# Attention's opening: rows ahead of weights, and the first batch's steps chunk by chunk with stacks loaded by halves

## What was changed

The weight tables `cos`, `sin` and `W_O` are loaded behind all other weights and have a semaphore of their own. VectorE splits the weights behind the normalization of batch 0's rows, and `W_O` at tick 20 of batch 0's projections. TensorE waits for the split weights only before the first product that uses them. Batch 0's steps run by chunk (chunk 0 of all four groups, then chunk 1); the other batches' by group, as before. Batch 0's stacks are loaded in two halves of 512 columns, each when its half is in scratch: group 0 alone, then groups 1 to 3 in one set of 12 transfers.

```diff
+    by_chunk = [(g, c, j) for c in range(CHUNKS) for g in range(GROUPS) for j in range(4 * c + 4)]
+    by_group = [(g, c, j) for g in range(GROUPS) for c in range(CHUNKS) for j in range(4 * c + 4)]
+    def steps_of(b):
+        return by_chunk if b == 0 else by_group
...
-                             (raw_kv[64:128, 0], w_dram["W_UK"]), (raw_kv[64:128, 1], w_dram["W_UV"]),
-                             (raw_o, w_dram["W_O"].rearrange("(k p) n -> p k n", p=P)),
-                             (cos[:], consts_dram["cos"]), (sin[:], consts_dram["sin"])):
+                             (raw_kv[64:128, 0], w_dram["W_UK"]), (raw_kv[64:128, 1], w_dram["W_UV"])):
                 sp.dma_start(dst, src).then_inc(weights_in, 16)
             sp.wait_ge(cleared, 1)
             sp.dma_start(raw_kr[:, :, 0:dr], w_dram["W_KR"].rearrange("(k p) n -> p k n", p=P)).then_inc(weights_in, 16)
+            for dst, src in ((cos[:], consts_dram["cos"]), (sin[:], consts_dram["sin"]),
+                             (raw_o, w_dram["W_O"].rearrange("(k p) n -> p k n", p=P))):
+                sp.dma_start(dst, src).then_inc(tables_in, 16)
...
+            def load_first_stacks(half):
+                sp.wait_ge(scratch_written, 16 * SCRATCH_DMAS * (half + 1))
+                cols = slice(512 * half, 512 * half + 512)
+                stack(0, 0, 1, cols, first_stacked[half][0])
+                stack(0, 1, GROUPS - 1, cols, first_stacked[half][1])
...
+                if after == 0:
+                    load_first_stacks(0)
                 if 0 <= before:
                     store_rows(before, 1)
                 if after < BATCH:
                     write_scratch(after, 1)
+                if after == 0:
+                    load_first_stacks(1)
+                if 0 < after < BATCH:
                     sp.wait_ge(scratch_written, 16 * SCRATCH_DMAS * 2 * (after + 1))
                     for g in range(GROUPS):
                         load_stacks(after, g)
...
+                if (w, t) == (-2, 44):
+                    split_weights()
+                if (w, t) == (-1, 20):
+                    split_output_weights()
...
             pe.wait_ge(ident_in, 16)
-            pe.wait_ge(weights_ready, 3)
...
+                if (kind, b, half) == ("KR", 0, 0):
+                    pe.wait_ge(weights_ready, 3)
...
-                if u == 0 and (c, j) == (0, 0):
-                    pe.wait_ge(stacked[g], 16 * STACK_DMAS * (b + 1))
+                if u == 0 and j == 0 and b == 0:
+                    pe.wait_ge(first_stacked[c][min(g, 1)], 16 * STACK_DMAS)
+                if u == 0 and (c, j) == (0, 0) and b > 0:
+                    pe.wait_ge(stacked[g], 16 * STACK_DMAS * b)
...
             for tick in TICKS:
+                if tick == 0:
+                    pe.wait_ge(weights_ready, 5)
```

More of the change, by code:

```diff
@@ L172, in attention @@
     SCRATCH_DMAS = 6
-    steps = [(g, c, j) for g in range(GROUPS) for c in range(CHUNKS) for j in range(4 * c + 4)]
-    STEPS = len(steps)
+    by_chunk = [(g, c, j) for c in range(CHUNKS) for g in range(GROUPS) for j in range(4 * c + 4)]
+    by_group = [(g, c, j) for g in range(GROUPS) for c in range(CHUNKS) for j in range(4 * c + 4)]
+    STEPS = len(by_group)
     ACCS = GROUPS * CHUNKS
@@ L181, in attention, with accs_of, step_of, last_step @@
     ALL_ACCS = BATCH * ACCS
-    last_step = [max(s for s in range(STEPS) if steps[s][:2] == divmod(ci, CHUNKS)) for ci in range(ACCS)]
+    def steps_of(b):
+        return by_chunk if b == 0 else by_group
+    def accs_of(b):
+        return [(g, c) for g, c, j in steps_of(b) if j == 0]
+    def step_of(s):
+        return steps_of(s // STEPS)[s % STEPS]
+    def last_step(b, g, c):
+        return b * STEPS + max(s for s in range(STEPS) if steps_of(b)[s][:2] == (g, c))
     def last_tick(gci):
-        return (gci // ACCS) * STEPS + last_step[gci % ACCS]
+        return last_step(gci // ACCS, *accs_of(gci // ACCS)[gci % ACCS])
     PROJECTION = {3: ("XT", 0, 0), 4: ("XT", 0, 1), 7: ("KR", 0, 0), 8: ("LAT", 0, 0), 11: ("QR", 0, 0), 12: ("QR", 0, 1),
@@ L277, in attention @@
         weights_in = sem("weights_in")
+        tables_in = sem("tables_in")
         ident_in = sem("ident_in")
@@ L294, in attention @@
         stacked = [sem(f"stacked{g}") for g in range(GROUPS)]
+        first_stacked = [[sem(f"first_stacked{half}{i}") for i in range(2)] for half in range(2)]
         scores_ready = sem("scores_ready")
@@ L315, in attention @@
         block = ctx.enter_context(nc.Block())
-        N_WEIGHTS = 14
+        N_WEIGHTS = 11
         POOL_STEPS_HALF = 5
@@ L334, in _ @@
             sp.dma_start(raw_kr[:, :, 0:dr], w_dram["W_KR"].rearrange("(k p) n -> p k n", p=P)).then_inc(weights_in, 16)
+            for dst, src in ((cos[:], consts_dram["cos"]), (sin[:], consts_dram["sin"]),
+                             (raw_o, w_dram["W_O"].rearrange("(k p) n -> p k n", p=P))):
+                sp.dma_start(dst, src).then_inc(tables_in, 16)
             def write_scratch(b, half):
                 cols = slice(512 * half, 512 * half + 512)
-                if b >= 2:
+                if b == 2:
+                    for i in range(2):
+                        sp.wait_ge(first_stacked[0][i], 16 * STACK_DMAS)
+                        sp.wait_ge(first_stacked[1][i], 16 * STACK_DMAS)
+                if b > 2:
                     for g in range(GROUPS):
-                        sp.wait_ge(stacked[g], 16 * STACK_DMAS * (b - 1))
+                        sp.wait_ge(stacked[g], 16 * STACK_DMAS * (b - 2))
                 sp.wait_ge(pool_step, POOL_STEPS_HALF * (2 * b + half + 1))
@@ L349, in write_scratch, with stack @@
                                      kq_parts[:, f, part, :, :]).then_inc(scratch_written, 16)
[L351 to L355, removed]
+            def stack(b, first, count, cols, done):
+                hs = slice(4 * first, 4 * (first + count))
                 for f, (dst, order) in enumerate(((k_stack, K_ORDER), (q_stack, Q_ORDER))):
@@ L358, in load_stacks @@
                         row = i * (dh + dr)
-                        sp.dma_start(dst[row:row + dh, hs, :],
-                                     heads_dram[b % 2, f, part, 64 * g:64 * g + 64, :].rearrange("(h r) n -> r h n", r=dh)).then_inc(stacked[g], 16)
+                        sp.dma_start(dst[row:row + dh, hs, cols],
+                                     heads_dram[b % 2, f, part, 64 * first:64 * (first + count), cols].rearrange("(h r) n -> r h n", r=dh)).then_inc(done, 16)
                 for i, part in enumerate(K_ORDER):
                     row = i * (dh + dr) + dh
-                    sp.dma_start(k_stack[row:row + dr, hs, :],
-                                 k_rope_dram[b % 2, part].unsqueeze(1).to_broadcast([dr, 4, SEQ])).then_inc(stacked[g], 16)
+                    src = k_rope_dram[b % 2, part, :, cols]
+                    sp.dma_start(k_stack[row:row + dr, hs, cols],
+                                 src.unsqueeze(1).to_broadcast([dr, 4 * count, cols.stop - cols.start])).then_inc(done, 16)
                 for i, part in enumerate(Q_ORDER):
                     row = i * (dh + dr) + dh
-                    sp.dma_start(q_stack[row:row + dr, hs, :],
-                                 q_rope_dram[b % 2, part, 32 * g:32 * g + 32, :].rearrange("(h r) n -> r h n", r=dr)).then_inc(stacked[g], 16)
+                    sp.dma_start(q_stack[row:row + dr, hs, cols],
+                                 q_rope_dram[b % 2, part, 32 * first:32 * (first + count), cols].rearrange("(h r) n -> r h n", r=dr)).then_inc(done, 16)
+            def load_first_stacks(half):
[3 more added lines that the diff above has]
+                stack(0, 1, GROUPS - 1, cols, first_stacked[half][1])
+            def load_stacks(b, g):
+                sp.wait_ge(scores_ready, 2 * (last_step(b - 1, g, CHUNKS - 1) + 1))
+                stack(b, g, 1, slice(0, SEQ), stacked[g])
             def load_residual(b, half):
@@ L533, in exponentials @@
             def exponentials(s, u):
-                g, c, j = steps[s % STEPS]
+                g, c, j = step_of(s)
                 q0 = 128 * max(0, j - 4 * c)
@@ L563, in _ @@
             dve.memset(psum[:, ACC_BANK:ACC_BANK + 2, :], 0.0).then_inc(acc_cleared, 1)
[L564 to L584, removed]
             steps_made = [0]
@@ L591, in then_wait, with split_weights, split_output_weights @@
                 dve.wait_ge(dve_step, steps_made[0])
+            def split_weights():
+                dve.wait_ge(weights_in, 16 * N_WEIGHTS)
+                for i in range(2):
+                    dve.tensor_copy(raw_qr[:, 1, :, i:dr:2], raw_qr[:, 0, :, 1 - i:dr:2])
+                    last = dve.tensor_copy(raw_kr[:, :, 32 + i:32 + dr:2], raw_kr[:, :, 1 - i:dr:2])
+                last.then_inc(weights_ready, 1)
+                dve.wait_ge(weights_ready, 1)
+                shares = ((w_latent[:, 0], w_latent[:, 1], raw_latent, 1.0), (w_kr[:, 0], w_kr[:, 1], raw_kr, 1.0),
```

(34 more changed lines are left out.)

## What the kernel has to compute

```python
def _L0_attn_ref(x, W_DQ, W_UQ, W_QR, W_DKV, W_UK, W_UV, W_KR, W_O):
    c_q = x @ W_DQ
    Qc = (c_q @ W_UQ).reshape(B, S, N_HEADS, D_H).transpose(0, 2, 1, 3)
    Qr = rope((c_q @ W_QR).reshape(B, S, N_HEADS, D_HR).transpose(0, 2, 1, 3))
    c_kv = x @ W_DKV
    Kc = (c_kv @ W_UK).reshape(B, S, N_HEADS, D_H).transpose(0, 2, 1, 3)
    Kr = jnp.broadcast_to(rope((x @ W_KR)[:, None, :, :]), (B, N_HEADS, S, D_HR))
    V = (c_kv @ W_UV).reshape(B, S, N_HEADS, D_H).transpose(0, 2, 1, 3)
    scores = jnp.einsum('bhqd,bhkd->bhqk', concat(Qc, Qr), concat(Kc, Kr))
    scores = where(causal, clip(scores, -80, 80), -inf)
    weights = softmax(scores / sqrt(24))
    attn = jnp.einsum('bhqk,bhkd->bhqd', weights, V)
    return attn.transpose(0, 2, 1, 3).reshape(B, S, 256) @ W_O

x = x + _layernorm(attn(_layernorm(x)))
x = x + _layernorm(ffn(_layernorm(x)))
```

## Where the time went without the edit

| | before |
|---|---|
| time, median of 3 runs | 2677.35 us (2676.53 to 2677.79) |
| time of the profiled execution | 2677.32 us |
| its span | 2675.5 us |
| granted TensorE clock, mean | 0.959 |
| TensorE matmul busy | 2456.4 us (92%) |
| VectorE busy | 2247.7 us (84%) |
| ScalarE busy | 1887.4 us (71%) |
| GpSimd busy | 636.5 us (24%) |

### Profiler output for the unedited kernel

The page is one execution under the profiler, slowest core; times in us unless marked ns, Lnnn a source line. Parts: engine busy times, 40 slices in busy tenths (PEclk is TensorE's granted clock), DMA queues, the critical chain, the costliest instruction groups (busy, mean ns, idle before and its releaser), DMA issues. The chain is left out here.

```text
span 2675.5 us, 42365 instructions
## 1 busy us (share of the span) xinstructions
PE 2456.4 (92%) x15736; PEld 1752.3 (65%) x15736; DVE 2247.7 (84%) x3849; ACT 1887.4 (71%) x3011; POOL 636.5 (24%) x427
## 2 busy tenths in 40 slices
PE   3799999999999975999999999999999999999997
PEld 2233333343333324888898888888888888888997
DVE  4588788888888786889999999999999999977555
ACT  1687877878777853667767777767776677765886
POOL 2112132212313112212121212121221212110676
PEclk8899999999999987999999999999999999999999
DMA  3552626446262621000000000000000000003332
GB/s 101 91 94 81 99 81 106 89 85 104 73 100 77 118 57 57 10 10 25 18 26 19 17 17 26 26 10 17 26 26 10 19 24 18 15 4 92 125 120 79
DMA packets 147327, 146.50 MB, mean 55 GB/s; under 512 B 19922, under 2 KB 127186, under 8 KB 147124
## 3 DMA queue, kind: packets, MB, share of 16 engines
q1 hardware_dynamic: 147124, 143.80, 23.7%
HBM read 97.22 MB, written 46.53 MB: 54 GB/s over the span
## 5 line engine op out<-in xcount | busy, mean ns | idle before, releaser
L540 ACT ACTIVATE probs<-psum_a 128x1024 f32<-128x1024 f32 (+3 forms) x768 | 599.7, 816 | 210.5 <-PE psum_a L897 207.4
L1623 PE MATMUL psum_f<-w,picked 128*128 128x256 f32 (+1 forms) x2304 | 716.1, 344 | 0.0
L1622 PE MATMUL psum_f<-w,picked 128*128 128x256 f32 x2304 | 622.1, 287 | 10.6 <-DVE picked L1434 10.0
L1623 PEld LDWEIGHTS psum_f<-w,picked 128*128 128x128 f32 x2304 | 444.2, 193 | 50.8
L1622 PEld LDWEIGHTS psum_f<-w,picked 128*128 128x128 f32 x2304 | 443.6, 193 | 15.0 <-issue 13.6
L897 PE MATMUL psum_a<-q_stack,k_stack 72*128 72x512 f16 (+3 forms) x1536 | 379.0, 336 | 37.6 <-DMA q_stack<-q_rope_scratch 17.6
L616 DVE TENSOR_SCALAR probs<-probs 128x2048 f32<-128x2048 f32 (+3 forms) x320 | 319.9, 1000 | 82.6 <-ACT probs L540 82.5
L1434 DVE TENSOR_TENSOR picked<-hid,masks 128x512 fp32r<-128x512 f32 x512 | 367.7, 779 | 6.7 <-PE psum_f L1623 3.5
L1267 ACT ACTIVATE gates<-psum_f 128x256 f32<-128x256 f32 (+1 forms) x384 | 184.9, 487 | 246.8 <-PE psum_f L1623 207.1
L912 PE MATMUL psum_a<-probs,v 128*17 128x512 f32 (+3 forms) x3072 | 333.8, 507 | 13.0 <-DVE probs L616 7.1
L897 PEld LDWEIGHTS psum_a<-q_stack,k_stack 72*128 72x128 f16 x1536 | 98.5, 99 | 368.3 <-ACT probs L540 206.8
(11 more groups left out here) (299 smaller groups left out, 5174.8 us busy)
## 6 DMA issues: line engine op xcount, KB each, us to landing
heads_scratch<-kq_parts SPq DMA_DIRECT2D x64, 256.0 KB
k_stack<-heads_scratch SPq DMA_DIRECT2D x96, 128.0 KB
q_stack<-heads_scratch SPq DMA_DIRECT2D x96, 128.0 KB
x_in<-x_dram SPq DMA_DIRECT2D x8, 1024.0 KB, 5.4
x_res<-x_dram SPq DMA_DIRECT2D x16, 512.0 KB, 5.9
xs<-x_scratch SPq DMA_DIRECT2D x16, 512.0 KB, 3.9
xf_scratch<-xs SPq DMA_DIRECT2D x16, 512.0 KB, 2.9
xf<-xf_scratch SPq DMA_DIRECT2D x16, 512.0 KB, 6.0
```

The source lines that it names most:

```text
L540: act.activation(probs[:, s % PROB_SETS, 2 * u:2 * u + 2, q0:512], psum[:, 2 * u:2 * u + 2, q0:512], ACT.Exp, scale=exp_scale).then_inc(ex ...
L1622: pe.matmul(soft_out, x, cols[:, 1], start=start, stop=stop)
L1623: return pe.matmul(gate_out, x, cols[:, 2] if it == 0 else cols[:, 0::2], start=start, stop=stop)
```

## Timing with the edit

The kernel now needs 0.8% less time.

| | before | after |
|---|---|---|
| time, median of 6 runs | 2677.61 us (2676.53 to 2678.46) | 2657.14 us (2650.19 to 2659.25) |
| ratio after/before | | 0.992, 95% interval 0.991 to 0.993 |
| time of the profiled execution | 2677.32 us | 2656.04 us |
| its span | 2675.5 us | 2654.3 us |
| granted TensorE clock, mean | 0.959 | 0.962 |

What follows compares the result with a forecast made beforehand. Two waits ahead of the steady stage were taken as the bound: VectorE idle until the last weight, and TensorE waiting 17.6 us for stacks. 27.5 less 3.5 gave 24 us: 2653 us predicted, range 2647 to 2665.

Steps and rivals of the forecast that it cites:

- The opening: 10.5 us earlier.: Before batch 0's projection: VectorE's first read of transposed rows moves from 29.18 to about 18.7 us, 10.5 us earlier.
- 14.6 us and 3.4 us of splitting: VectorE's opening: normalization ends at about 14.6 us, then weight splitting, 4.5 us less 1.1 for W_O, precedes the first read.
- The wait for the stacks, 17.6 us, goes.: Before batch 0's attention: TensorE's 17.6 us wait vanishes; first scores move from 80.3 to 52 or 53, 27 to 28 us.
- The second half of the stacks is in time.: Batch 0's attention: the stacks' second half, wanted from about 87 us, is there by then.
- 3 us come back at the fifth step, where the set for groups 1 to 3 lands at 60 to 64 us.: Batch 0: first-half stacks of the other three groups land at 60 to 64, wanted at 61; 3 us put on this.
- the 3.5 that the sum took off for everything: Whole kernel: the total loss, 3.5 us, subtracted from the 27.5 us gain; 3 us was for late stacks and accumulators.
- The order of steps leaves the sum of work alone.: Batch 0's attention: running its steps by chunk does not change the sum of work; no cost was given.
- 1 KB rows double the stacks' transfer time.: Batch 0's stack loads: strongest way to a slower kernel, starving batch 0 at both halves: 2684 us; chance of slower 0.03.

Runs made afterwards that it cites:

- the first experiments: Four runs: rows first alone; chunk order with halves alone; on the kernel after, a set per group; all batches by chunk: 2664.58, 2667.20, 2651.19, 2661.06 us.

## Looking back

### Why the prediction was right, and which of its terms were too small

The measured gain is 20.5 us (2677.6 to 2657.1 us); 24 us had been forecast. The main cause of the measured gain is that two waits in series in front of batch 0's attention went: VectorE no longer holds x back behind the weights, and TensorE no longer waits 17.6 us for the stacks. At the first scores this gave 28.5 us (27.6 in a second profile of the same kernel). Alone, the reordered opening gave 14.1 us (10.4 at the first scores), and the order by chunk with stacks by halves 11.5 us (17.9 at the first scores, 7.9 left at batch 1).

- **The opening: 10.5 us earlier.** Right: VectorE's first read of transposed rows moved from 29.18 to 18.33 us, 10.8 us. (The prediction's own terms, 14.6 us and 3.4 us of splitting, make 18.0 and not the 18.7 that it names; the difference is small either way.)
- **The wait for the stacks, 17.6 us, goes.** Right: the first scores moved from 80.3 to 51.8 us, without a wait. It needs both ingredients. With stacks by halves but batch 0 still by group, the fifth step waited 15.9 us and the kernel took 2666.3 us, as without the halves.
- **The second half of the stacks is in time.** Right: behind the fifth step no wait of TensorE in batch 0 is put down to a transfer.
- **3 us come back at the fifth step, where the set for groups 1 to 3 lands at 60 to 64 us.** This is the term that failed, by its size. The set landed at 65.3 us, the wait was 3.9 us, and the lead fell by 5.2 us (28.5 to 23.3). What the sum had no term for is the clock. After the pause TensorE ran at 1.2 GHz from 65.3 to 75.5 us, and the next step took 3.87 instead of 2.30 us. With a set of loads for each group, in smaller transfers, the stacks landed earlier, the wait went, the clock stayed up, and the kernel took 2651.2 us, 27.5 us below the kernel before. This one wait and its tail were worth 6 to 7 us, twice the 3.5 that the sum took off for everything (of which 0.5 us had no term). The Trainium skill's "TensorE: Matmul & The Clock Gate", section "What's actually happening", has the lower clock as the default that activity releases. The trace agrees with that with a delay only: in the pause itself, 61.9 to 65.3 us, the full clock was granted, and behind it 0.50, until the clock rose again after 10.2 us in which TensorE was busy for 10.16.
- **"The order of steps leaves the sum of work alone."** True of the work and not quite of the time. From the fifth step to batch 1, at a mean clock that reads 1.00, batch 0 took 98.6 us by chunk (in the kernel with a set for each group) and 97.3 us by group (in the kernel with the opening alone): 1.3 us. The kernel before took 98.5 us there, as it had a stretch at low clock, so against it nothing of this shows. Whether the order costs the later batches something, 0.6 us each by the medians, is within the spread of the executions.
- **1 KB rows double the stacks' transfer time.** This was the way to a slower kernel and did not come. With the DMA engines full and scratch writes beside the stacks, they moved 99 GB/s in 48 to 56 us, against 119 to 134 GB/s for 2 KB rows in 68 to 84 us of the kernel before. But with the same 1 KB rows in smaller transfers they moved 112 to 138 GB/s in 48 to 56 us and weren't full. So a cost of the short rows is not shown.

The sum of the measured terms: 28.5 us less 5.2 at the fifth step, less 3.8 from there to batch 1, is 19.5 us. The 3.8 us are low clock: this kernel took 102.3 us for that stretch at a mean clock of 0.94, and with a set for each group, in the same order, it was 98.6 us at 1.00. 2.6 of them fall before step 13, behind the wait; 1.2 go with a second stretch at 1.2 GHz, from 102.8 to 106.2 us, and whether the wait had a part in that one is open.

### What to carry to other kernels

When transfers of one set serve several consumers, try a set for each consumer in the order of use: the same bytes in four sets instead of two were worth 6 us here. Look then at when each set landed. Here even the last one landed sooner (60.4 instead of 65.3 us), so smaller transfers or less competition were enough, and the separate semaphores were not needed; what semaphores alone would have given was not tried. Price a new wait on TensorE with the slow steps behind it: 3.9 us of wait cost nearly 7. Splitting a load by halves paid only with an order of work that uses the first half long enough; with the old order the wait just moved from the first step to the fifth. And compare leads only at points behind the same work: a kernel that does its light steps first is ahead for a while.

### What the runs showed of the hardware

The transfers into few partitions were the slow ones, even with all 16 DMA engines busy. In the kernel before, x and the scratch moved at up to 330 to 390 GB/s, the stacks, which go to 16 or 8 partitions at a time, at 119 to 134 GB/s. The Trainium skill's "SBUF — State Buffer", section "Door 1: The DMA port swizzle (why `[64,N]` ≈ `[32,N]`)", gives 104 GB/s for one transfer into 16 partitions and 328 for all; the traces of this case lie near these, somewhat above. No run here changed the number of partitions alone.

The granted clock of TensorE did not go with what the engine did at that moment. In the kernel after it was 0.50 while TensorE computed the first four steps, 1.00 in 3.4 us of standing still, and 0.50 again for 10.2 us of full work.

The ten executions of the kernel after spread over 11 us (2650.19 to 2661.54). The kernel before stayed within 2 us in its first six, but it spread over 5.8 us (2674.39 to 2680.16) in the seven executions beside the first experiments. So that the wait on transfers widens the spread is not shown. Two profiles of the kernel after have this wait at 3.87 and 2.34 us and differ by 2.8 us in all.
